# The last column of a gathered table as a unit of its own, filling matmuls on TensorE, and zeros moved between engines

**Trace summary.** The page is one execution under the profiler, slowest core; times in us unless marked ns, Lnnn a source line. Parts: engine busy times, 40 slices in busy tenths (PEclk is TensorE's granted clock), DMA queues, the critical chain, the costliest instruction groups (busy, mean ns, idle before and its releaser), DMA issues.

```text
span 149.7 us, 1759 instructions
## 1 busy us (share of the span) xinstructions
PE 80.1 (54%) x444; PEld 57.2 (38%) x444; DVE 115.1 (77%) x417; ACT 32.4 (22%) x73; POOL 106.0 (71%) x123
## 2 busy tenths in 40 slices
PE   0001000003303020038999999999899989996751
PEld 0000000002202010027877576775767566765321
DVE  3699999999999997599376969989598789651230
ACT  3000000000000000002234435254434453344231
POOL 5787777777777777777777777777777777777400
PEclk9999999999999999999999999999999999999555
DMA  3133211111111111111111111111111111111100
GB/s 82 10 51 58 50 13 14 15 13 14 13 14 14 14 14 16 16 14 18 14 14 14 14 16 18 14 16 14 14 14 14 20 14 14 18 14 14 14 4 2
DMA packets 6943, 2.75 MB, mean 18 GB/s; under 512 B 5036, under 2 KB 6908, under 8 KB 6930
## 3 DMA queue, kind: packets, MB, share of 16 engines
q0 software_dynamic: 3488, 1.85, 12.5%
q1 hardware_dynamic: 2610, 0.75, 2.3%
q10 hardware_dynamic: 832, 0.01, 0.3%
HBM read 2.60 MB, written 0.01 MB: 17 GB/s over the span
## 4 chain that ended last, share of the span: by engine, by line
POOL 68%; issue 23%; DMA 3%; PE 2%; POOLq 1%; ACT 1%; DVE 1%; DVEq 0%
POOL direct L365 40%; POOL pool L365 27%; DMA direct<-in_rows,direct_row 2%; DMA idx_first<-in_r_idx 1%; POOLq L123 1%; PE xt L835 1%; PE sums L868 0%; PE end_bank L892 0%; PE end_bank L900 0%; POOLq L380 0%; ACT h L952 0%; ACT ends L958 0%; ACT x L947 0%; ACT y L966 0%; DVE direct_wide L766 0%
## 5 line engine op out<-in xcount | busy, mean ns | idle before, releaser
L365 POOL DMA_INDIRECT direct<-in_rows,direct_row x64 | 61.5, 961 | 20.1 <-issue 19.2
L365 POOL DMA_INDIRECT pool<-in_rows,pool_row x45 | 42.5, 944 | 13.7 <-issue 13.7
L947 ACT COPY x<-xt 114x512 f32<-114x512 f32 (+2 forms) x36 | 18.9, 526 | 80.8 <-PE xt L835 60.8
L843 PE MATMUL xt<-to_sample,pool 128*114 128x256 f32 x106 | 28.3, 389 | 0.0
L880 PE MATMUL sums<-x,w_win 114*82 114x256 f32 x106 | 27.8, 384 | 0.0
L731 DVE TENSOR_SCALAR to_sample<-tables,sample 128x256 f32<-128x256 f32 x53 | 25.2, 475 | 0.0
L843 PEld LDWEIGHTS xt<-to_sample,pool 128*114 128x114 f32 x106 | 17.8, 178 | 6.2 <-issue 2.9
L880 PEld LDWEIGHTS sums<-x,w_win 114*82 114x82 f32 x106 | 16.1, 153 | 5.8
L835 PE MATMUL xt<-ident,direct_wide 128*114 128x128 f32 x32 | 7.5, 368 | 16.7 <-DVE direct_wide L766 14.8
L729 DVE TENSOR_SCALAR tables<-tables,got_field 128x6 f32<-128x6 f32 x53 | 11.8, 223 | 5.5 <-PE xt L843 2.9
L581 DVE TENSOR_TENSOR to_slot<-slot_i,tables 128x3072 bf16<-128x3072 uint32 x4 | 13.4, 3347 | 0.0
(11 more groups left out here) (136 smaller groups left out, 112.6 us busy)
## 6 DMA issues: line engine op xcount, KB each, us to landing
direct<-in_rows,direct_row POOLq DMA_INDIRECT x64, 2.4
pool<-in_rows,pool_row POOLq DMA_INDIRECT x45, 2.4
w_win<-in_W SPq DMA_DIRECT2D x17, 24.0 KB
idx<-in_r_idx SPq DMA_DIRECT2D x1, 208.0 KB, 2.9
w_rows<-in_W SPq DMA_DIRECT2D x1, 88.0 KB
idx_first<-in_r_idx SPq DMA_DIRECT2D x1, 4.0 KB, 1.8
w<-in_W ACTq DMA_DIRECT2D x1, 8.0 KB, 2.2
w<-in_W ACTq DMA_DIRECT2D x1, 0.1 KB, 2.7
```

What stands on the lines that cost most here:

```text
L365: nc.gpsimd.indirect_dma_start(out=rows, out_offset=None, in_=rows_dram, in_offset=bass.IndirectOffsetOnAxis(ap=numbers, axis=0)).then_inc ...
L843: last = nc.tensor.matmul(xt[k % 2][0:X_ROWS, j * SPAN:(j + 1) * SPAN], lhsT=pool[:, v, TURN], rhs=to_sample[:, m % AHEAD, j, :], start=Tr ...
L947: nc.scalar.copy(x[k % 2][0:rows, 0:width], xt[k % 2][0:rows, 0:width]).then_inc(x_kept, 1)
```

**Starting point.**

- time, median of 3: 151.4 us (150.97 to 151.54)
- time of the profiled execution: 151.43 us
- its span: 149.7 us
- its mean granted TensorE clock: 0.961
- busy: TensorE / VectorE / ScalarE / GpSimd: 80.1 / 115.1 / 32.4 / 106.0 us
- chain that ended last: GpSimd 68%, issue 23%, DMA 3%, TensorE 2%
- last gather on GpSimd: starts 139.51 us, 0.94 us long
- last `direct_squares` (waits for the last rows): starts 142.00 us
- last sigmoid on ScalarE: starts 146.84 us
- issue of the store: 147.12 us

**Computes.**

```python
B, F, V, E = (2048, 26, 12500, 16)
D1, D2 = (64, 32)
f_ix = jnp.arange(F)[None, :]
linear_term = fm_bias + lin_w[f_ix, idx].sum(axis=1)
e = fm_emb[f_ix, idx]
s = e.sum(axis=1)
sum_of_square = (s * s).sum(axis=-1)
square_of_sum = (e * e).sum(axis=(1, 2))
fm_out = linear_term + 0.5 * (sum_of_square - square_of_sum)
d = dnn_emb[f_ix, idx].reshape(B, F * E)
h = jax.nn.relu(d @ W1 + b1)
h = jax.nn.relu(h @ W2 + b2)
dnn_out = (h @ W3 + b3)[:, 0]
comb = jnp.stack([fm_out, dnn_out], axis=1)
return jax.nn.sigmoid((comb @ Wf + bf)[:, 0])
```

**Modification.** The block closes without the drain on GpSimd. The last column of the last tile (`last_field`) becomes a unit of its own with its own W1 rows (`w1_field`), 34 rows instead of 114, and the other three columns of that tile are a direct piece before it. `stay_busy` puts 512-column bf16 matmuls, whose result nobody reads, between the last steps on TensorE. `left_wide` is zeroed by a ScalarE copy of a row of zeros instead of a VectorE memset. New semaphores go with these steps (not shown).

```diff
     FETCHES += [("direct", TILES - 1, i) for i in range(DIRECT)]
-    UNITS += [("direct", len(PIECES) - 1, [])]
+    UNITS += [("direct", len(PIECES) - 1, []), ("field", TILES - 1, [])]
     N = len(UNITS)
-    halves_of = [[VISITS[v][1] for v in vs] if kind == "visits" else [PIECES[n][0] // HT] for kind, n, vs in UNITS]
+    halves_of = [[PIECES[n][0] // HT] if kind == "direct" else [n // HT] if kind == "field" else
+                 [VISITS[v][1] for v in vs] for kind, n, vs in UNITS]
     visit_units = [k for k in range(N) if UNITS[k][0] == "visits"]
     OPENS = [min(k for k in range(N) if h in halves_of[k]) for h in range(NH)]
-    FINAL = [max(k for k in range(N) if h in halves_of[k]) for h in range(NH - 1)] + [N - 2, N - 1]
-    assert sorted(set(FINAL)) == FINAL and UNITS[N - 2][1] == len(PIECES) - 2
-    assert all(k + 3 <= N - 2 for k in FINAL[:-2])
+    FINAL = [max(k for k in range(N) if h in halves_of[k]) for h in range(NH - 1)] + [N - 3, N - 1]
+    assert sorted(set(FINAL)) == FINAL and UNITS[N - 3][1] == len(PIECES) - 2
+    assert all(k + 3 <= N - 3 for k in FINAL[:-2])
     assert all(FINAL[h] < OPENS[h + 4] for h in range(NH - 4))
...
         ones = sb("ones", [P, 1])
+        zero_row = sb("zero_row", [P, WIDE])
 
...
         direct = sb("direct", [P, TILES, DIRECT, ROW])
+        last_field = sb("last_field", [P, ROW + 1])
+        last_field_squares = sb("last_field_squares", [P, E])
+        w1_field = sb("w1_field", [ROW + 1, WIDE])
         direct_wide = sb("direct_wide", [P, TILES, D_ROWS])
...
 
-        block = ctx.enter_context(nc.Block())
+        def fields_of(d):
+            return DIRECT - (d == len(PIECES) - 1)
+
+        block = ctx.enter_context(nc.Block(no_gpsimd_drain=True))
 
...
             sp.dma_start(w1_direct[DIR, 0:D1], W1[S * E:F * E, :]).then_inc(w1_loaded, 16)
+            sp.dma_start(w1_field[0:E, 0:D1], W1[(F - 1) * E:F * E, :]).then_inc(w1_field_loaded, 16)
             for i, f in enumerate(LOWS):
                 sp.dma_start(w1_win[TERMS:X_ROWS, i, 0:D1], W1[f * E:(f + WIN) * E, :]).then_inc(w1_loaded, 16)
+
+            sp.wait_ge(ident_made, 2)
+            sp.dma_start(w1_field[E:ROW + 1, D1:WIDE], ident[0:TERMS, 0:TERMS]).then_inc(w1_field_loaded, 16)
 
...
                         gp.wait_ge(direct_made, 1 if n < HT else 2)
-                    fetch(direct[:, n, i, :], direct_row[:, n, i:i + 1], direct_landed[n])
+                    if (n, i) == (TILES - 1, DIRECT - 1):
+                        fetch(last_field[:, 0:ROW], direct_row[:, n, i:i + 1], last_field_landed)
+                    else:
+                        fetch(direct[:, n, i, :], direct_row[:, n, i:i + 1], direct_landed[n])
                 else:
...
             nc.vector.memset(direct_wide[:, :, AT.stop:DIR.start], 0.0)
+            nc.vector.memset(zero_row[:], 0.0).then_inc(zero_row_made, 1)
             nc.vector.memset(ones_b[:], 1.0)
+            nc.vector.memset(direct_wide[:, TILES - 1, DIR.stop - E:DIR.stop], 0.0)
             nc.vector.memset(ones[:], 1.0)
...
             step(nc.vector.memset(w1_direct[:], 0.0))
+            step(nc.vector.memset(w1_field[:], 0.0))
             settle()
             nc.vector.memset(w1_win[:], 0.0).then_inc(zeros_made, 1)
-            step(nc.vector.memset(left_wide[:], 0.0))
 
...
 
+            dve.wait_ge(left_zeroed, 1)
             left = dve.value_load(left_i[0:1, 0:1], min_val=0, max_val=B * S)
...
                     dve.wait_ge(direct_summed, d)
+                w = fields_of(d)
                 for i in range(n):
-                    dve.wait_ge(direct_landed[t + i], 16 * DIRECT)
-                step(nc.vector.tensor_tensor(direct_squares[:, 0:n], direct[:, ts, :, FM], direct[:, ts, :, FM], ALU.mult))
+                    dve.wait_ge(direct_landed[t + i], 16 * w)
+                step(nc.vector.tensor_tensor(direct_squares[:, 0:n, 0:w], direct[:, ts, 0:w, FM], direct[:, ts, 0:w, FM],
+                                             ALU.mult))
                 step(nc.vector.tensor_reduce(direct_wide[:, ts, DIR_TERMS.start:DIR_SQ],
-                                             direct[:, ts, :, FM_LIN].rearrange("p t i e -> p t e i"), AX.X, ALU.add))
-                settle()
-                nc.vector.tensor_reduce(direct_wide[:, ts, DIR_SQ], direct_squares[:, 0:n].rearrange("p t i e -> p t (i e)"),
+                                             direct[:, ts, 0:w, FM_LIN].rearrange("p t i e -> p t e i"), AX.X, ALU.add))
+                settle()
+                nc.vector.tensor_reduce(direct_wide[:, ts, DIR_SQ],
+                                        direct_squares[:, 0:n, 0:w].rearrange("p t i e -> p t (i e)"),
                                         AX.X, ALU.add).then_inc(direct_summed, 1)
+
+            def square_field():
+                dve.wait_ge(last_field_landed, 16)
+                step(nc.vector.tensor_tensor(last_field_squares[:], last_field[:, FM], last_field[:, FM], ALU.mult))
+                settle()
+                nc.vector.tensor_reduce(last_field[:, ROW:ROW + 1], last_field_squares[:], AX.X, ALU.add
+                                        ).then_inc(last_field_squared, 1)
 
...
             make_ends()
-            for k in range(N - 1):
+            for k in range(N - 2):
                 unit(k)
...
             end_fm(len(PARTS) - 2)
-            unit(N - 1)
+            unit(N - 2)
+            square_field()
             end_fm(len(PARTS) - 1)
...
                                                 rhs=ident[:], start=True, stop=True)
+                elif kind == "field":
+                    pe.wait_ge(last_field_squared, 1)
+                    last = nc.tensor.matmul(xt[k % 2][0:ROW + 1, 0:P], lhsT=last_field[:], rhs=ident[:],
+                                            start=True, stop=True)
                 else:
...
                                             rhs=x[k % 2][0:D_ROWS, 0:tiles * P], start=k == OPENS[h],
-                                            stop=k == FINAL[n],
+                                            stop=n < len(PIECES) - 1 and k == FINAL[n],
                                             skip_group_check=n == len(PIECES) - 1)
...
                         last = add_left(h)
+                elif kind == "field":
+                    pe.wait_ge(w1_field_loaded, 32)
+                    last = nc.tensor.matmul(sums(n // HT, all_rows, n, 1), lhsT=w1_field[:], rhs=x[k % 2][0:ROW + 1, 0:P],
+                                            start=False, stop=True, skip_group_check=True)
                 else:
...
 
-            for k in range(N - 1):
+            def stay_busy(n):
+                for _ in range(n):
+                    nc.tensor.matmul(tables[:], lhsT=ones_b[:], rhs=to_slot[:, 0:512 // P, :].rearrange("p s c -> p (s c)"),
+                                     start=True, stop=True)
+
+            for k in range(N - 2):
                 turn(k)
...
                     third(FINAL.index(k - 3))
+            first(N - 3)
+            stay_busy(1)
+            second(len(PARTS) - 2)
+            stay_busy(1)
+            third(len(PARTS) - 2)
+            stay_busy(2)
+            turn(N - 2)
+            stay_busy(1)
+            turn(N - 1)
             first(N - 2)
-            second(len(PARTS) - 2)
-            third(len(PARTS) - 2)
-            turn(N - 1)
             first(N - 1)
+            stay_busy(1)
             second(len(PARTS) - 1)
+            stay_busy(1)
             third(len(PARTS) - 1)
...
             act.dma_start(scal[:, 3:5], Wf.rearrange("a b -> b a").broadcast_to([P, 2])).then_inc(small_loaded, 16)
+            act.wait_ge(zero_row_made, 1)
+            nc.scalar.copy(left_wide[:], zero_row[:].unsqueeze(1).broadcast_to([P, TILES, WIDE])).then_inc(left_zeroed, 1)
             act.wait_ge(small_loaded, 16 * 8)
...
                     t, tiles = PIECES[n]
+                    w = fields_of(n)
                     for j in range(tiles):
-                        act.wait_ge(direct_landed[t + j], 16 * DIRECT)
-                    nc.scalar.copy(direct_wide[:, t:t + tiles, DIR].rearrange("p t (i e) -> p t i e", e=E),
-                                   direct[:, t:t + tiles, :, DNN]).then_inc(direct_put, 1)
+                        act.wait_ge(direct_landed[t + j], 16 * w)
+                    nc.scalar.copy(direct_wide[:, t:t + tiles, DIR.start:DIR.start + w * E].rearrange(
+                        "p t (i e) -> p t i e", e=E), direct[:, t:t + tiles, 0:w, DNN]).then_inc(direct_put, 1)
                     rows, width = D_ROWS, tiles * P
+                elif kind == "field":
+                    rows, width = ROW + 1, P
                 else:
...
 
-            for k in range(N - 1):
+            for k in range(N - 2):
                 keep(k)
...
             end_third(len(PARTS) - 2)
+            keep(N - 2)
             keep(N - 1)
...
             end_second(len(PARTS) - 1)

```

(5 more changed lines are left out.)

**Effect.** New time over old: 0.9915, so faster.

The kernel with the change takes 150.74 us (median of 20 runs, 148.85 to 152.33) against 151.26 us (20 runs, 150.78 to 151.99); the ratio is 0.9915, 95% interval 0.9893 to 0.9936. The ratio leaves out runs over 1.5% above a kernel's fastest, eight of the twenty here, so it speaks for the better runs of a kernel whose spread has grown from 1.2 to 3.5 us. By the medians of all twenty runs of each, 150.74 against 151.26 us, the ratio is 0.9965. The profiled execution took 149.40 us, its span is 147.6 us (149.7 before).

What follows compares the result with a forecast made beforehand. GpSimd's gathers bound the kernel, so only time behind the last gather can change: 0.26 us for VectorE plus 0.9 for the clock, less 0.2 for TensorE order, about 1.0 off; drain 0 to 0.3. Predicted 150.4 us, range 149.5 to 151.6.

Steps and rivals of the forecast that it cites:

- The drain: On GpSimd at the kernel's close: runs beside the close, as GpSimd is idle from 140.45 us; removal gives 0 to 0.3 us.
- The clock: TensorE behind the last landing: half clock from about 137.9 us, back before the last transpose or during the last product; 0.9 us off.
- 1.0 us of work behind the last landing: Last tile, the sum: 0.26 us for VectorE and 0.9 for the clock, 0.2 back for the order on TensorE.
- the four TensorE steps of the last tile: Behind the last landing: 128 columns go from 0.73 to about 0.43 us; at full clock about 1.1 us less.
- VectorE gave 0.28 us for 0.26: Last tile, one column left: VectorE has two operations of 16 elements instead of three of 64 and 68; some 0.26 us less.
- The order of two transposes and two products on TensorE: Last tile: they stand in order, the first three columns' product falling into the gap of ScalarE's copy; costs 0.2 us.
- The other side: TensorE's last tile: clock stays half, fillers and second transpose push the last product to about 144.7; 152.1 us; slower 0.16.
- The zeros: Moved from VectorE to ScalarE: took 1.15 us in a stretch the gathers do not wait for; given nothing.

**Why the time was predicted right and two of its steps were wrong.**

The prediction was 150.4 us, faster, with 149.5 to 151.6 as its range. The measured 150.74 us lies in it, and the direction is right: 0.85% by the ratio, 0.3% by the medians of all runs. It came about otherwise than argued in two steps, so that the time came out so near is in part luck.

**The drain.** The prediction let the drain on GpSimd run beside the close, as GpSimd has nothing to do from 140.45 us on, and gave its removal 0 to 0.3 us. With the drain taken out alone the median fell from 151.06 to 150.56 us. It does run beside, but it is long: where the drain is in the kernel, the span ends 9.2 to 9.3 us after GpSimd's last gather, wherever the store stands. Three profiles show it: store issued at 147.12 and the end at 149.7 (the kernel before); 146.40 and 149.7 (filling matmuls added alone); 146.44 and 150.4 (the change and four more filling matmuls, drain kept; last gather 0.7 us later). In all five profiles without the drain the span ends 1.90 to 1.98 us after the store's issue. The drain itself has no row, so where it begins is not shown, only that its end follows the last gather and not the store. So before the change the drain stood some 0.6 us behind the store's own end (2.58 less 1.98), and it hid everything that could be gained on TensorE. This is the main cause of the measured outcome, together with the clock: with the drain taken out alone the ratio was 0.9972, with the filling matmuls alone 0.9996, with the change 0.9915. By the medians of all runs the change as it stands brought no more than the drain's removal (0.52 and 0.50 us), since its clock fell in 12 of 20 runs. With four more filling matmuls, which held the clock, it took 149.3 us; with the drain put back into that version the time was 151.85 us, although the clock was at 0.982 or more. The sum of the prediction counted 1.0 us of work behind the last landing as time saved; without the removal of the drain it would have been worth nothing.

**The clock.** The prediction took for given that the grant falls at about 137.9 us, after 1.2 us in which TensorE waits, and that the added matmuls bring it back before the last transpose. No profile shows it coming back. With the change it stays at full past 145 us in the profiled run, through the same wait for the rows of the last tile but one (1.14 us, 136.58 to 137.72), and over the runs it comes out one way or the other: a mean clock of 0.988 or more in 8 of 20, at 148.85 to 150.27 us, 0.972 or less in 12, at 150.34 to 152.33. The filling matmuls hold the clock rather than regain it: without them none of 12 runs was above 0.976, and with four more of them in that wait all six runs were at 0.995 or more and took 149.3 us. The moment of a fall differs too: about 137.9 us in the profile of before, 139.3 in that of the change without filling matmuls, 142.1 in that with the drain alone removed, whose TensorE program is that of the kernel before. The Trainium skill, page "TensorE: Matmul & The Clock Gate", section "What's actually happening", says that the window in which TensorE's activity is watched runs free and does not start anew with a kernel, so that the moment of a change varies from run to run. The runs here agree in that the moment varies (137.9 and 142.1 us with the same program); that this is the reason for it no run here shows.

**The sizes.** At full clock the four TensorE steps of the last tile take 0.38 to 0.44 us (0.43 was estimated for 128 columns) instead of 0.55 to 0.74, 1.04 us less together; 0.9 was counted. VectorE gave 0.28 us for 0.26. The order of two transposes and two products on TensorE was charged 0.2 us: it cost nothing at full clock, and about 0.23 us at half clock (the change without its filling matmuls), where the split shows no gain (0.9972, as with the drain alone removed). Behind the last gather the profiled run saved 1.50 us up to the store against 1.0 us forecast: 1.04 and 0.28, and 0.18 because the last rows were ready earlier. It is a run whose clock was full all the way; the runs in which the clock fell bring the median back to 0.5 us.

**The other side.** The slower case, a clock that stays at half while the filling matmuls delay the last product, was priced at 152.1 us (its 0.8 us on 151.4 make 152.2). Eight of the 20 runs took 151.52 to 152.33 us at a clock of 0.958 to 0.963, and that looks like it. But without filling matmuls five of 12 runs took 151.19 to 151.59 us, 0.5 us and more above the other seven, so they are not all of it: gathers that come late, as below, are a rival. None of the eight was profiled, so their cause stays open.

**The zeros.** Their move was counted as nothing, and the two profiles agree: the last gather starts at 139.51 us in both kernels. The runs as a whole do not settle it. Where the drain is kept, the end follows the last gather, and the version with the change, four more filling matmuls and the drain took 152.11 to 152.24 us in five of 10 runs, where the kernel before took 151.99 us or more in 4 of 64. The profiled one of the five has its last gather at 140.23 us. So something in that version delays the gathers more often; no run moved the zeros alone, and whether they do it is not shown.

**What to carry to other kernels.**

Before shortening the work that leads to the last store, compare how long after its issue the span ends in two versions: if the end does not move with the store, something else closes the kernel, and here it was a drain whose end follows the last gather. Changes can hide each other: the filling matmuls were worth nothing alone (0.9996), and 1.4 us with the drain gone and the tile split, once they held the clock in every run (0.9972 without any, 0.9876 with the seven of the change and four more, of 151.06 us). Filling matmuls belong into the first wait that risks the clock, not only into those behind it, and a kernel that sits on the edge of keeping its clock should be judged by the clocks and times of many runs, not by one profile: here the profile was 2.1 us shorter and the median 0.5.

**What the runs showed that was not expected.**

- The drain on GpSimd takes the end of the span to 9.2 to 9.3 us after the last of 109 gathers, though in the kernel before the rows of that gather land 1.5 us after GpSimd has issued it (140.45 to 141.91 us).
- The clock was kept through 1.14 us without work in one run and lost after 1.17 us in another.
- One early gather takes longer than the usual 0.94 us: 1.80 us before and after the change, 2.42 us in the version with the drain put back, 1.26 us with the drain alone removed. The delay is carried to the last gather. In all eight profiles this gather ends 0.80 to 0.81 us after the end of one operation of VectorE, a TENSOR_SCALAR of 352 elements that takes 0.28 us, while the next one of 352 elements takes 0.53. The kernel before, then the version with the drain put back:

```profile
7.45 1.80 POOL L365 DMA_INDIRECT direct<-in_rows,direct_row  x1 [0.30 <-issue]
8.16 0.28 DVE L473 TENSOR_SCALAR capped<-idx 128x352 f32<-128x352 int32 x1
...
5.09 2.42 POOL L383 DMA_INDIRECT direct<-in_rows,direct_row  x1 [0.30 <-issue]
6.42 0.28 DVE L496 TENSOR_SCALAR capped<-idx 128x352 f32<-128x352 int32 x1
```

The Trainium skill, page "SBUF — State Buffer", section "SBUF: two separate sides", says that GpSimd cannot write the descriptors of its DMAs while VectorE runs an operation of a mode that holds the ports they share. In seven of the eight profiles the gather would have overlapped this operation at its usual 0.94 us, and these would agree. But another TENSOR_SCALAR of 352 elements (9.59 to 9.93 us in the kernel before) stands beside a gather from 9.55 us on that took 0.94. The gather of 2.42 us would have ended 0.39 us ahead of it, so why it was held is not shown. Memsets of VectorE beside a gather did not lengthen it (0.94 us from 6.20 us on beside one from 5.65 to 6.87 in the kernel before). No run moved the operation, so the cause stays open.
